# Two-layer graph attention: where GpSimd's indexed adjacency loads and ScalarE's node copy stand in the tile

**Trace summary.** One profiled execution on the slowest core, in us unless ns is written; L12 is line 12 of the kernel. 1 busy time (PEld: TensorE's weight loads), 2 busy tenths in 40 slices (PEclk: granted clock), 3 DMA queues, 4 the chain that ended last, 5 costly groups with the idle time before them and its releaser, 6 DMA issues.

```text
span 2265.1 us, 46517 instructions
## 1 busy us (share of the span) xinstructions
PE 2016.6 (89%) x16866; PEld 1708.1 (75%) x16866; DVE 1778.2 (79%) x2733; ACT 1123.6 (50%) x1097; POOL 762.0 (34%) x819
## 2 busy tenths in 40 slices
PE   4558888888888988889898969999999999999998
PEld 2337777777767777777777858888888888888887
DVE  5668787877778777787877768888888888888885
ACT  3467666676666766667676433332222222333331
POOL 5655565555656655565555410000000000000000
PEclk9999999999999999999999989999999999999999
DMA  5558777766777776776766570000000000000000
GB/s 184 138 170 284 262 271 271 270 239 257 266 263 270 268 264 256 263 276 261 273 259 258 197 164 29 28 28 28 28 28 28 28 28 28 28 28 28 27 27 11
DMA packets 104788, 357.40 MB, mean 158 GB/s; under 512 B 12336, under 2 KB 61744, under 8 KB 67888
## 3 DMA queue, kind: packets, MB, share of 16 engines
q0 software_dynamic: 36864, 268.45, 31.2%
q1 hardware_dynamic: 65584, 71.73, 11.3%
q10 hardware_dynamic: 2304, 16.78, 2.3%
HBM read 314.84 MB, written 42.07 MB: 158 GB/s over the span
## 4 chain that ended last, share of the span: by engine, by line
PE 47%; DMA 19%; ACT 14%; issue 14%; DVE 3%; POOL 1%; POOLq 0%; SPq 0%; DVEq 0%; ACTq 0%
PE acc L560 46%; DMA adj_sb<-in_adj_dram,adj_index 17%; ACT sign_a L622 8%; ACT sign_z L635 4%; DMA node_rows<-row_parts 2%; POOL adj_sb L422 1%; DMA masks<-in_x_dram 1%; ACT centred_t L597 1%; DVE ext L812 1%; PE ps_h L512 1%; PE acc L529 0%; ACT b_and_d L608 0%; DVE sign_z L846 0%; DVE masks L884 0%; ACT row_parts L610 0%
## 5 line engine op out<-in xcount | busy, mean ns | idle before, releaser
L560 PE MATMUL acc<-node_rows,masks 128*128 128x258 f16 x16384 | 1896.4, 277 | 26.0 <-DVE masks L891 13.0
L560 PEld LDWEIGHTS acc<-node_rows,masks 128*128 128x128 fp8e4 x16384 | 1622.8, 99 | 282.4 <-issue 16.4
L622 ACT ACTIVATE sign_a<-adj_sb 128x2048 int8<-128x2048 int32 x256 | 486.1, 1900 | 305.0 <-DMA adj_sb<-in_adj_dram,adj_index 300.7
L635 ACT ACTIVATE sign_z<-t_row,neg_s 128x2048 int8<-128x2048 f32 x256 | 503.9, 1994 | 2.0 <-DVE masks L884 1.9
L422 POOL DMA_INDIRECT adj_sb<-in_adj_dram,adj_index x256 | 447.3, 1747 | 121.6 <-issue 94.6
L641 ACT ACTIVATE part_a<-acc,coef_a 128x258 f32<-128x258 f32 x128 | 60.2, 471 | 710.1 <-PE acc L560 701.0
L831 DVE TENSOR_SCALAR sign_z<-t_row,neg_s 128x2048 int8<-128x2048 f32 x256 | 327.0, 1279 | 2.9 <-issue 2.4
L891 DVE TENSOR_SCALAR masks<-masks 128x2048 uint32<-128x2048 uint32 x256 | 311.7, 1217 | 0.3
L884 DVE STREAM_TRANSPOSE masks<-sign_z 128x2048 uint32<-128x2048 uint32 x128 | 294.9, 2304 | 0.1
L512 PE MATMUL ps_h<-w_ext,centred_t 128*128 128x133 f32 x256 | 85.8, 430 | 180.1 <-ACT centred_t L597 172.7
L819 DVE SCALAR_TENSOR_TENSOR row_parts<-ext,b_and_d,row_parts 128x129 f16<-128x129 f32 x256 | 90.4, 355 | 176.6 <-ACT row_parts L610 176.2
(11 more groups left out here) (87 smaller groups left out, 695.5 us busy)
## 6 DMA issues: line engine op xcount, KB each, us to landing
node_rows<-row_parts SPq DMA_DIRECT2D x128, 129.0 KB, 2.2
node_rows<-node_rows SPq DMA_DIRECT2D x32, 516.0 KB, 11.7
mask_bytes<-pair_a ACTq DMA_DIRECT2D x16, 1024.0 KB, 4.9
pair_a<-mask_bytes SPq DMA_DIRECT2D x16, 1024.0 KB, 4.8
adj_sb<-in_adj_dram,adj_index POOLq DMA_INDIRECT x256, 9.0
x_old<-in_x_dram SPq DMA_DIRECT2D x64, 64.0 KB, 2.5
x_after_layer<-x_new SPq DMA_DIRECT2D x64, 64.0 KB, 2.9
x_old<-x_after_layer SPq DMA_DIRECT2D x64, 64.0 KB, 1.8
```

Of the source, the lines that this page charges most:

```text
L560: mm = pe.matmul(acc[T.p][s][:, 0:ROW], stationary[s][:, c // BYTES, c % BYTES, :], node_rows[:, c, ROW * s:ROW * (s + 1)], start=(c == 0) ...
L622: nc.scalar.activation(sign_a[:, T.p, SPAN * r:SPAN * (r + 1)], adj_sb[:, r, :], ACT.Sign, scale=-1.0) \
L635: nc.scalar.activation(sign_z[:, T.p, SPAN * r:SPAN * (r + 1)], t_row[:], ACT.Sign, scale=-1.0, bias=neg_s[:, ds(RGROUPS * T.t + r, 1)]).t ...
```

**Starting point.**

| | before |
|---|---|
| median of 3 runs | 2281.99 us (2279.98 to 2282.03) |
| profiled execution, its own time | 2267.0 us |
| its span in the profile | 2265.1 us |
| granted TensorE clock, mean of the span | 0.968 |
| TensorE busy | 2016.6 us (89%) |
| VectorE busy | 1778.2 us (79%) |
| ScalarE busy | 1123.6 us (50%) |
| GpSimd busy | 762.0 us (34%) |

**Computes.**

```python
def layer(h, adj, W, b, a1, a2, b_a):          # b_a is zero in layer 1
    Wh = h @ W + b                             # layer 0 uses W.T
    e = (Wh @ a1)[:, None] + (Wh @ a2)[None, :] + b_a
    e = where(e > 0, e, 0.2 * e)
    attention = softmax(where(adj > 0, e, -9e15), axis=1)
    return attention @ Wh

x = x + layer(relu(layernorm(x)), adj, ...)    # layer 0
x = x + layer(relu(layernorm(x)), adj, ...)    # layer 1
```

**Modification.** GpSimd's load of a whole tile is split into one call per row group and one that steps the index. In layer 0 these calls now stand between the parts of the node work of the same tile: the first behind the reciprocal deviation, the second and third behind the sums, the fourth behind the row parts. The loads run five tiles ahead of the node work in place of four, so that each waits for a cast of the tile that ScalarE has in hand in the same step. ScalarE's copy of the turned node tile moves ahead of its first cast. In the sweep of the first nodes GpSimd does the same work in the same order as before.

```diff
-LOADS_AHEAD = 4
+LOADS_AHEAD = 5
...
-            def load_adj(T):
-
-                pool.wait_ge(index_ready, QUADS + T.t)
-                for r in range(RGROUPS):
-                    if T.u is not None or T.k:
-                        pool.wait_ge(cast_done, RGROUPS * (T.t - 1) + r + 1)
-                    pool.nop(nofuse=True)
-                    pool.indirect_dma_start(out=adj_sb[:, r, :], out_offset=None, in_=adj_rows_of_2048,
-                                            in_offset=bass.IndirectOffsetOnAxis(ap=adj_index[:, T.p, r:r + 1], axis=0)) \
-                        .then_inc(adj_loaded[r], 16)
+            def load_adj(T, r):
+
+                if r == 0:
+                    pool.wait_ge(index_ready, QUADS + T.t)
+                if T.u is not None or T.k:
+                    pool.wait_ge(cast_done, RGROUPS * (T.t - 1) + r + 1)
+                pool.nop(nofuse=True)
+                pool.indirect_dma_start(out=adj_sb[:, r, :], out_offset=None, in_=adj_rows_of_2048,
+                                        in_offset=bass.IndirectOffsetOnAxis(ap=adj_index[:, T.p, r:r + 1], axis=0)) \
+                    .then_inc(adj_loaded[r], 16)
+
+            def advance_index(T):
+
                 if T.u is None and T.k == 0:
                     pool.engine_nop().then_inc(index_ready, 1)
                 else:
                     pool.tensor_scalar(adj_index[:, 1 - T.p, :], adj_index[:, 1 - T.p, :], float(2 * QUADS * TILE), 1.0,
                                        ALU.add, ALU.mult).then_inc(index_ready, 1)
 
+            def load_all(T):
+                for r in range(RGROUPS):
+                    load_adj(T, r)
+                advance_index(T)
...
-            def node_rest(l, T):
+            def node_sums(l, T):
...
-                if l == 0:
-                    return
+
+            def node_high(l, T):
+
...
-                def body(T):
-                    if l and T.u is None and T.k == TILES - 2:
-                        pool.wait_ge(S[0].turned, TILES)
-                        build_picks()
-                    if l == 0 and T.u is None and T.k == HEAD - 1:
-                        load_adj(Tile(0))
-                    if l and T.plus(LOADS_AHEAD).exists:
-                        load_adj(T.plus(LOADS_AHEAD))
-                    if T.exists:
-                        node_step(l, T)
-                    rest = T.plus(l - 1)
-                    if rest.exists:
-                        node_rest(l, rest)
-
-                sweep(pool, body, trail=1 - l, step=[NODE_STEP, 2][l], tail=[NODE_STEP, LOADS_AHEAD][l])
+                def first_nodes(T):
+                    if T.u is None and T.k == HEAD - 1:
+                        load_all(Tile(0))
+                    if T.exists:
+                        node_step(0, T)
+                    if T.plus(-1).exists:
+                        node_sums(0, T.plus(-1))
+
+                def layer_0_tile(T):
+                    if T.u is None and T.k == TILES - 2:
                         pool.wait_ge(S[0].turned, TILES)
                         build_picks()
+                    later = T.plus(LOADS_AHEAD)
+                    node_step(1, T)
+                    if later.exists:
+                        load_adj(later, 0)
+                    node_sums(1, T)
+                    if later.exists:
+                        load_adj(later, 1)
+                        load_adj(later, 2)
+                    node_high(1, T)
+                    if later.exists:
+                        load_adj(later, 3)
+                        advance_index(later)
+
+                if l == 0:
+                    sweep(pool, first_nodes, trail=1, step=NODE_STEP)
+                else:
+                    sweep(pool, layer_0_tile, tail=LOADS_AHEAD + 1)
...
-                if ahead.exists:
-                    cast(ahead, 0)
                 if before.exists:
                     node_copy(1, before)
                 if ahead.exists:
+                    cast(ahead, 0)
                     z_sign(0, ahead, 0)
                     cast(ahead, 1)
```

More of the change, by code:

```diff
@@ L464, in _ @@
                 if l:
-                    load_adj(Tile(1))
+                    load_all(Tile(1))
                     pool.wait_ge(S[0].nat_ps, 1)
@@ L469, in _ @@
                     for k in range(2, LOADS_AHEAD):
-                        load_adj(Tile(k))
-                def body(T):
-                    if l and T.u is None and T.k == TILES - 2:
+                        load_all(Tile(k))
+                def first_nodes(T):
[7 more added lines that the diff above has]
+                    if T.u is None and T.k == TILES - 2:
                         pool.wait_ge(S[0].turned, TILES)
                         build_picks()
-                    if l == 0 and T.u is None and T.k == HEAD - 1:
-                        load_adj(Tile(0))
-                    if l and T.plus(LOADS_AHEAD).exists:
-                        load_adj(T.plus(LOADS_AHEAD))
-                    if T.exists:
-                        node_step(l, T)
-                    rest = T.plus(l - 1)
-                    if rest.exists:
-                        node_rest(l, rest)
-                sweep(pool, body, trail=1 - l, step=[NODE_STEP, 2][l], tail=[NODE_STEP, LOADS_AHEAD][l])
+                    later = T.plus(LOADS_AHEAD)
[14 more added lines that the diff above has]
+                    sweep(pool, layer_0_tile, tail=LOADS_AHEAD + 1)
         @block.tensor
```

**Predicted.** Layer 0's 17.86 us tile was taken as bound by a loop through GpSimd's late first load, no engine being full. With the loop open, a 16.0 us tile saves 1.9 us over 64 tiles, about 120 us: 2162 us, 2115 to 2235.

**After the run.** New time over old: 0.9489, so faster.

| | before | after |
|---|---|---|
| median | 2282.01 us (2279.98 to 2283.51, 4 runs) | 2165.59 us (2162.17 to 2167.56, 4 runs) |
| profiled execution, its own time | 2267.0 us | 2164.1 us |
| its span in the profile | 2265.1 us | 2162.2 us |
| granted TensorE clock, mean of the span | 0.968 | 0.99 |

The ratio is 0.9489, 95% interval 0.9472 to 0.9505: 116.4 us off.

A forecast was written before the change was run, and what follows sets the result against it.

The forecast's parts named there:

- The main cause: Layer 0, GpSimd's first load issued behind the node work: ScalarE waits 274 us in 1000, 4.9 a tile.
- Both ends of the loop go: Layer 0 tile: ScalarE's wait for the first load (274 us in 1000) and TensorE's for the copy (124) both end.
- One tile earlier against the node work: GpSimd's loads in layer 0: each issued as its group is freed, so the first should land well before its cast.
- may delay VectorE by about 2 us a tile: Third load ahead of GpSimd's half of the row parts: about 2 us a tile, which VectorE was said to hold.
- VectorE's 14.8 of 17.9 us: VectorE's busy time a tile, from 947 us over the layer and its ends, against the tile before of 17.86 us.
- Then TensorE sets the pace: Layer 0 after the change: TensorE bounds the tile, 15.1 us at layer 1's rate or 16.2 at today's.
- 15.1 us at layer 1's rate: TensorE's tile in layer 0: 14.3 us from layer 1's 916 us over 64 tiles, plus 0.8 for node matmuls.
- since four engines within 3 us of one another will still meet: Layer 0 tile: reason given for taking 16.0 us, between TensorE's 15.1 and 16.2.
- The 0.8 us for node matmuls: TensorE's node matmuls in a layer 0 tile: 0.8 us added to layer 1's 14.3 us a tile.
- The rival: GpSimd's node work in layer 0, lengthened by spread loads, becomes the loop: 18.3 us a tile, 2310 us; slower given 0.05.

**Why the prediction was right, and where it was not.**

The forecast was 2162 us, within 2115 to 2235; measured were 2165.59 us, 116.4 us less than before.

**The main cause: the first of four indexed loads was issued too late, and closed a loop that set the tile; issuing it ahead of the node work opens the loop.** Right, and shown. In the kernel before, GpSimd issued the first load only after its node work, which waited for an exponent behind ScalarE's third cast:

```profile
724.65 0.19 ACT L608 ACTIVATE b_and_d<-ext 128x2 f32<-128x2 f32 x1
...
725.10 0.38 POOL L460 TENSOR_SCALAR row_parts<-ext,b_and_d 128x129 f16<-128x129 f32 x1 [2.45 <-ACT b_and_d L608]
```

The load's place had been free since 717.19 us, and it was issued at 725.98. It landed after ScalarE wanted it, in 1000 us ScalarE waited 274 us for loads, and that moved everything behind it. With GpSimd's loads spread and ScalarE's order left as it was, the kernel took 2164.0 us against 2275.42 us of the kernel before beside it, the full gain. With only the first of the four loads ahead of the sums and row parts, and the copy moved, it took 2086.06 us. There the first load was issued 5.7 us behind the cast that frees its place, in the tile that was read, and its cast did not wait: it need not follow that cast at once, as long as it does not stand behind the wait for the exponent. After the change ScalarE's wait for loads is 4.6 us in 900, and the tile fell from 17.90 to 16.17 us.

**"Both ends of the loop go", with the copy moved ahead of the first cast as one of them.** Wrong for the copy. It needed no moving: once the first load is early, the cast ahead of the copy does not wait long, and TensorE's 124 us in 1000 of waiting for the copy go without the move (2164.0 us without it, 2165.59 with it, both near 0.95 of the kernel before). Alone, the move gained 14.1 us: TensorE's wait shifted from the projection to the turn, and the loop stayed closed. The 124 us were a consequence of the late load and not a second cost.

**"One tile earlier against the node work".** A wrong reading of the code. A burst for four tiles ahead at the head of a step and one for five ahead at the end of the step before are the same order of instructions. The fourth load stands where it stood; what changed is the place of the first three within the step.

**The third load, ahead of GpSimd's half of the row parts, "may delay VectorE by about 2 us a tile, which VectorE's 14.8 of 17.9 us can hold".** The size was right, 2.05 us a tile, and the conclusion wrong: it was held against the old tile, not against the 16.0 us that the prediction itself forecast, which 14.8 and 2 exceed. The 14.8 was too high as well, since its window holds the ends of the layer: within the tiles of the kernel before VectorE is busy 586.89 of 750 us, which is 14.01 us of 17.90 (window, its length, PE, PEld, DVE, ACT and POOL busy us, granted clock, DMA share, GB/s):

```profile
300.00:1050.00 750.00, 651.32 (x5476) 551.59 (x5474) 586.89 (x879) 510.99 (x420) 441.05 (x378) 0.96 0.71 263
```

After the change, from 300 to 1050 us, VectorE is busy 647.62 of 750 us, or 13.96 us of a 16.17 us tile; with 2.05 us of waiting that is 16.0 us. VectorE's order is full, and the wait is what holds the tile at 16.2. With GpSimd's row part put ahead of the second and third load the wait went, and the kernel took 2086.06 us: a change in the order of loads that gained 116 us had left 78 more behind it.

**"Then TensorE sets the pace", 15.1 us at layer 1's rate, and 16.0 "since four engines within 3 us of one another will still meet".** TensorE did not set the pace: it is busy 697.17 of 750 us, 15.03 us of the 16.17 us tile. The 16.0 was an allowance for unnamed meetings that came out as one nameable wait, VectorE's for GpSimd's row part; the number was right for a reason that the sum did not contain, and that it came within 0.2 us of the tile was luck. TensorE's own tile was over-sized as well: in the kernel with only the first load moved, where TensorE is busy 740.20 of 750 us, a tile takes 14.91 us, of which 14.7 are TensorE's. The 0.8 us for node matmuls had been taken from rows in which they ran slow behind the wait: the projection's matmuls took 363 ns on average before and 276 after. That is only a part of the 0.4 us. Another is that rows of one engine overlap: in that run the chunks (737.2 us), the projection (19.9) and the turn (13.9) add up to 771.0 us, while TensorE is busy 740.20.

**The rival, that the spread loads take GpSimd long enough for its node work to become the loop at 18.3 us and 2310 us in all.** Its size did not come: a load takes GpSimd 1769 ns after the change and took 1788 before, and the tile is 16.17 us. Its kind did: GpSimd's row part behind two loads is what VectorE waits for, so GpSimd's node work stands in the loop that sets the tile, by its place and not by slower loads.

**What to carry to other kernels.**

Where an engine waits for a load, look at when the place that it fills was freed and what its issuer did in between: here 8.8 us lay between the two, and only the first load of four had to move. When work is put ahead of something that another engine waits for, hold the new wait against the tile that is forecast and not against the tile of before; 2 us that fit into 17.9 set the pace at 16.2. And two waits that stand one behind the other (the cast for its load, the projection for the copy behind the cast) were one cost here: removing the later one alone gained 14.1 us, and most of the wait moved to another place.

**What the runs showed of the hardware.**

TensorE's wait of 4.52 us cost more than its length. In the kernel before, a stretch of 96 matmuls behind a wait of 0.72 us and one behind a wait of 4.52 us read so (window, its length, PE, PEld, DVE, ACT and POOL busy us, granted clock, DMA share, GB/s):

```profile
717.80:728.50 10.70, 10.70 (x98) 9.35 (x96) 9.20 (x18) 9.61 (x8) 5.16 (x7) 1.00 0.54 212
737.50:750.70 13.20, 13.20 (x97) 10.64 (x96) 6.52 (x14) 9.52 (x8) 5.99 (x7) 0.81 0.55 204
```

The granted clock was 1.00 while TensorE worked before the long wait (728.5 to 732.4 us), was 0.50, the level of 1.2 GHz, behind it from 738 to 742 us, and was 1.00 again, 2.4 GHz, from 744 to 750.7, after matmuls without a pause. Over the stretch that is 0.81, and about the same number of matmuls takes 2.5 us more. The Trainium skill (TensorE: Matmul & The Clock Gate, section HAM oscillation) has it that waits between groups of matmuls bring the lower clock back; these two rows agree.

TensorE's work in a tile fell with its waits: 651.32 / 750 of 17.90 us is 15.54 us before, 697.17 / 750 of 16.17 us is 15.03 after, and 740.20 / 750 of 14.91 us is 14.71 where it hardly waits. As VectorE's order sets the tile after the change, no run here shows it as a source of the 116 us.

One of GpSimd's small operations took over twice as long at another place in the tile. Its reciprocal deviation (128 x 1 elements) took 731 ns on average from 300 to 1050 us before and 1713 ns after, the same instruction. Three lines of the timeline after:

```profile
715.21 1.28 DVE L853 TENSOR_SCALAR sign_z<-t_row,neg_s 128x2048 int8<-128x2048 f32 x1
715.36 1.76 POOL L446 TENSOR_TENSOR rstd<-var_eps,minus_half 128x1 f32<-128x1 f32 x1
...
716.60 2.28 DVE L868 SCALAR_TENSOR_TENSOR sign_z<-sign_z,sign_a 128x2048 uint32<-128x2048 uint32 x1
```

It starts 0.15 us into VectorE's sign and ends at 717.12, 0.63 us after that has ended at 716.49. With only the first load moved it takes 791 ns on average, and 633 ns in the median. The Trainium skill (SBUF — State Buffer, section SBUF: two separate sides) says that VectorE and GpSimd share a pair of ports, and that a GpSimd operation or a VectorE one of certain kinds (in a mode that uses two ports, or with two inputs in SBUF) holds them for a whole instruction while the other blocks. The three lines fit it, but not every tile does so plainly: one tile earlier the operation starts at 698.80, 0.19 us ahead of the sign at 698.99, and still takes 1.49 us. No run here isolates it, and it is not what set the time.
